# The sum over the inner units: GpSimd products and two reductions, or sixteen VectorE instructions in four chains

## The edit

GpSimd's products and the tile hw_ffn go. VectorE takes the 16 slices of h_ffn (128 x 128 each) one after the other, each with its column of W2 as a scalar for every partition: the first four are multiplied into four tiles g_part, the next twelve are multiplied and added to them in turn, so that each instruction waits for the one four places before it. Two adds and a third join the four parts in g_sum_sb. ScalarE's activations of the next block wait for VectorE's steps instead of GpSimd's products. Wout's raw weights are staged in a tile of their own.

```diff
@@ -138,8 +139,8 @@
         s_low = sb("s_low", [P, P])
         s_ffn = sb("s_ffn", [P, P])
         h_ffn = sb("h_ffn", [P, INNER, P])
-        hw_ffn = sb("hw_ffn", [P, INNER, P])
-        g_half = [sb(f"g_half{i}", [P, P]) for i in range(2)]
+        stage = sb("stage", [P, KC, D])
+        g_part = [sb(f"g_part{i}", [P, P]) for i in range(CHAINS)]
         g_sum_sb = sb("g_sum_sb", [P, P])
         g_hi_sb = sb("g_hi_sb", [P, P], F32R)
         g_parts = sb("g_parts", [P, TILES, P], F32R)
...
@@ -401,22 +402,6 @@
             def add_v_bias(b):
                 add_bias(b, v_turned, v_col, bv_col, v_ready)
 
-            def w2_products(b, i):
-
-                if isinstance(b, int):
-                    if b > 0:
-                        pool.wait_ge(g_halved, 2 * (b - 1) + i + 1)
-                else:
-                    pool.wait_ge(g_halved, (b - 1) * 2 + (i + 1))
-                if isinstance(b, int):
-                    pool.wait_ge(h_ready, 2 * b + i + 1)
-                else:
-                    pool.wait_ge(h_ready, b * 2 + (i + 1))
-                half = slice(HALF_I * i, HALF_I * i + HALF_I)
-                nc.gpsimd.tensor_tensor(hw_ffn[:, half], h_ffn[:, half],
-                                        w2_col[:, half].unsqueeze(2).to_broadcast([P, HALF_I, P]),
-                                        ALU.mult).then_inc(hw_ready, 1)
-
             def ln1_center(b):
 
                 wait_block(pool, ln1_sum, TILES, b)
...
@@ -473,13 +458,8 @@
                     ln1_factors(s + 1)
                 if live(s - 1):
                     normalise(s - 1)
-                if live(s - 3):
-                    w2_products(s - 3, 0)
                 if live(s):
                     add_bias(s, k_turned, k_col, bk_col, k_ready)
-                if live(s - 3):
-                    w2_products(s - 3, 1)
-                if live(s):
                     add_bias(s, q_turned, q_col, bq_col, q_ready)
                 if live(s + 2):
                     ln1_center(s + 2)
...
@@ -496,12 +476,8 @@
 
             def tail(e, f):
 
-                w2_products(e, 0)
                 ln2(f)
-                w2_products(e, 1)
                 x1_plus_bout2(f, f % 2)
-                w2_products(f, 0)
-                w2_products(f, 1)
 
             ln1_center(0)
             ln1_factors(0)
...
@@ -561,7 +537,7 @@
             def relus(b, i):
 
                 if not isinstance(b, int) or b > 0:
-                    wait_half(act, hw_ready, b - 1, i)
+                    act.wait_ge(g_step, (b - 1) * INNER + (HALF_I * i + HALF_I))
                 if i == 0:
                     wait_block(act, s_biased, TILES, b)
                 for n in range(HALF_I * i, HALF_I * i + HALF_I):
...
@@ -796,13 +772,25 @@
 
             def sum_hidden(b):
 
+                wait_block(dve, g_halved, 2, b - 1)
+                wait_block(dve, g_summed, 1, b - 1)
+                for n in range(INNER):
+                    if n % HALF_I == 0:
+                        wait_half(h_ready, b, n // HALF_I)
+                    part = g_part[n % CHAINS]
+                    if n < CHAINS:
+                        nc.vector.tensor_scalar(part[:, :], h_ffn[:, n, :], w2_col[:, n:n + 1], None,
+                                                ALU.mult).then_inc(g_step, 1)
+                    else:
+                        dve.wait_ge(g_step, b * INNER + (n - CHAINS + 1))
+                        nc.vector.scalar_tensor_tensor(out=part[:, :], in0=h_ffn[:, n, :], scalar=w2_col[:, n:n + 1],
+                                                       in1=part[:, :], op0=ALU.mult, op1=ALU.add).then_inc(g_step, 1)
+                wait_block(dve, g_step, INNER, b)
                 for i in range(2):
-                    wait_half(hw_ready, b, i)
-                    nc.vector.tensor_reduce(g_half[i][:, :],
-                                            hw_ffn[:, HALF_I * i:HALF_I * i + HALF_I].rearrange("p i t -> p t i"),
-                                            AX.X, ALU.add).then_inc(g_halved, 1)
+                    nc.vector.tensor_tensor(g_part[i][:, :], g_part[i][:, :], g_part[i + 2][:, :],
+                                            ALU.add).then_inc(g_halved, 1)
                 wait_block(dve, g_halved, 2, b)
-                nc.vector.tensor_tensor(g_sum_sb[:, :], g_half[0][:, :], g_half[1][:, :], ALU.add).then_inc(g_summed, 1)
+                nc.vector.tensor_tensor(g_sum_sb[:, :], g_part[0][:, :], g_part[1][:, :], ALU.add).then_inc(g_summed, 1)
 
             def g_low(b):
```

More of the change, by code:

```diff
@@ L55 @@
 DEPTH = 3
+CHAINS = 4
 UNROLL = 2
@@ L149, in preln_block @@
         wq_raw = h_ffn[:, :, :].rearrange("p i t -> p (i t)").rearrange("p (c n) -> p c n", c=KC)
-        wo_raw = hw_ffn[:, :, :].rearrange("p i t -> p (i t)").rearrange("p (c n) -> p c n", c=KC)
+        wo_raw = stage[:, :, :]
         wu_raw = x1b[0][:, :, :].rearrange("p t d -> p (t d)").rearrange("p (h two d) -> p h two d", two=2, d=DH)
@@ L237, in preln_block @@
         h_ready = sem("h_ready")
-        hw_ready = sem("hw_ready")
+        g_step = sem("g_step")
         g_halved = sem("g_halved")
```

## What the kernel has to compute

```python
def _L0_ffn_ref(x, Win, bin_, W1, b1, W2, b2, Wout, bout):   # M = 64, INNER = 16
    s = jnp.einsum('btd,dm->btm', x, Win) + bin_
    h = jax.nn.relu(s[..., None] * W1 + b1)
    g = jnp.einsum('btmh,mh->btm', h, W2) + b2
    out = jnp.einsum('btm,md->btd', g, Wout) + bout
    return out

x = x + _L0_attn_ref(_layernorm(x), Wq, bq, Wdown, bdown, Wup, bup, Wout, bout)
x = x + _L0_ffn_ref(_layernorm(x), Win, bin_, W1, b1, W2, b2, Wout, bout)
```

## Baseline

| | |
|---|---|
| time, median of 3 runs | 1011.19 us (1008.51 to 1011.38) |
| span of the profiled execution | 1004.8 us |
| VectorE (DVE) busy | 913.8 us, 91% |
| TensorE (PE) busy | 846.3 us, 84% |
| GpSimd (POOL) busy | 657.3 us, 65% |
| ScalarE (ACT) busy | 623.3 us, 62% |
| chain that ended last | DVE 46%, PE 40%, issue 8%, ACT 4%, POOL 1% |
| largest group on the chain | DVE g_half L801, 11% |
| GpSimd's products, L416 | 64 of 1901 ns, 121.7 us |
| VectorE's reductions, L801 | 64 of 1988 ns, 125.1 us |

### Its profile

One profiled execution on the slowest core, in us unless ns is written; L12 is line 12 of the kernel. 1 busy time (PEld: TensorE's weight loads), 2 busy tenths in 40 slices (PEclk: granted clock), 3 DMA queues, 4 the chain that ended last, 5 costly groups with the idle time before them and its releaser, 6 DMA issues.

```text
span 1004.8 us, 20852 instructions
## 1 busy us (share of the span) xinstructions
PE 846.3 (84%) x7552; PEld 702.5 (70%) x7552; DVE 913.8 (91%) x1325; ACT 623.3 (62%) x1416; POOL 657.3 (65%) x589
## 2 busy tenths in 40 slices
PE   4798988888998888898888899888899888889653
PEld 3677877777777777787777787777777777778542
DVE  5799999999999999999999999999999999999854
ACT  5646775566675666666656667656667656655554
POOL 4667766776765676666676675667676667667442
PEclk9899999899988998989989998998999988999875
DMA  8431322322322331322331232233132223122101
GB/s 226 116 101 49 95 73 87 95 58 68 94 79 79 93 87 41 91 86 76 89 94 46 80 94 73 86 92 89 36 94 89 74 88 94 32 74 74 53 21 42
DMA packets 36110, 80.54 MB, mean 80 GB/s; under 512 B 13424, under 2 KB 13936, under 8 KB 36080
## 3 DMA queue, kind: packets, MB, share of 16 engines
q1 hardware_dynamic: 36080, 80.14, 27.6%
HBM read 38.17 MB, written 16.78 MB: 55 GB/s over the span
## 4 chain that ended last, share of the span: by engine, by line
DVE 46%; PE 40%; issue 8%; ACT 4%; POOL 1%; DMA 0%; DVEq 0%; POOLq 0%; ACTq 0%
DVE g_half L801 11%; PE ps L947 10%; PE ps L977 9%; DVE v_col L716 6%; DVE q_col L716 6%; PE ps L960 6%; PE ps L1048 5%; DVE k_col L716 4%; DVE x L823 4%; PE ps L928 4%; DVE v_rows L744 3%; PE ps L988 3%; DVE oT_lo L699 3%; DVE pT L785 2%; DVE g_parts L812 2%
## 5 line engine op out<-in xcount | busy, mean ns | idle before, releaser
L568 ACT ACTIVATE h_ffn<-s_ffn,b_col,w_col 128x128 f32<-128x128 f32 x512 | 201.1, 481 | 1.6 <-DVE s_ffn L794 0.8
L416 POOL TENSOR_TENSOR hw_ffn<-h_ffn,w_col 128x1024 f32<-128x1024 f32 x64 | 121.7, 1901 | 60.7 <-ACT h_ffn L568 60.7
L440 POOL TENSOR_TENSOR prob<-prob,p_rsum 128x512 f32<-128x512 f32 x64 | 66.7, 1063 | 122.8 <-DVE p_rsum L779 122.8
L1048 PE MATMUL ps<-w2o_hi,g_parts 128*128 128x512 f32 x64 | 40.2, 628 | 115.7 <-DVE g_parts L812 112.1
L801 DVE TENSOR_REDUCE g_half<-hw_ffn 128x128 f32<-128x1024 f32 x64 | 125.1, 1988 | 6.5 <-POOL hw_ffn L416 6.5
L609 ACT ACTIVATE g_hi_sb<-g_sum_sb,b_col 128x128 fp32r<-128x128 f32 x32 | 12.9, 402 | 171.9 <-DVE g_sum_sb L805 171.8
L1048 PEld LDWEIGHTS ps<-w2o_hi,g_parts 128*128 128x128 f32 x64 | 17.3, 271 | 127.3 <-DVE g_parts L812 120.9
L947 PE MATMUL ps<-k_diag,q_col 128*32 128x128 f32 x2048 | 100.7, 378 | 0.7 <-issue 0.7
L947 PEld LDWEIGHTS ps<-k_diag,q_col 128*32 128x32 f32 x2048 | 85.1, 154 | 20.8 <-issue 17.3
L398 POOL TENSOR_TENSOR k_col<-k_col,bk_col 128x1024 f32<-128x1024 f32 x32 | 77.3, 2416 | 16.0 <-DVE k_col L716 16.0
L387 POOL TENSOR_TENSOR rstd<-mean_var,eps 128x2 f32<-128x2 f32 x32 | 6.2, 194 | 119.0 <-DVE mean_var L710 119.0
(11 more groups left out here) (115 smaller groups left out, 2411.7 us busy)
## 6 DMA issues: line engine op xcount, KB each, us to landing
x_tok<-in_L_attn_x_dram SPq DMA_DIRECT2D x32, 512.0 KB, 4.4
k_diag<-k_col SPq DMA_DIRECT2D x128, 128.0 KB, 2.4
x_res<-in_L_attn_x_dram SPq DMA_DIRECT2D x32, 512.0 KB, 5.1
out_dram<-out_tok SPq DMA_DIRECT2D x32, 512.0 KB, 3.0
p_diag<-pT SPq DMA_DIRECT2D x256, 32.0 KB, 1.9
h_ffn<-in_L_attn_Wq_dram SPq DMA_DIRECT2D x1, 1024.0 KB, 8.2
hw_ffn<-in_L_attn_Wout_dram SPq DMA_DIRECT2D x1, 1024.0 KB, 7.5
x1b<-in_L_attn_Wup_dram SPq DMA_DIRECT2D x1, 512.0 KB, 6.0
```

The costliest lines, as they stand in the source:

```text
L416: nc.gpsimd.tensor_tensor(hw_ffn[:, half], h_ffn[:, half], w2_col[:, half].unsqueeze(2).to_broadcast([P, HALF_I, P]), ALU.mult).then_inc(h ...
L440: nc.gpsimd.tensor_tensor(prob[:, t], prob[:, t], p_rsum[:, t, :].unsqueeze(2).to_broadcast([P, QUAD * R, H]), ALU.mult).then_inc(p_ready, 1)
L568: last = nc.scalar.activation(h_ffn[:, n, :], s_ffn[:, :], ACT.Relu, bias=b1_col[:, n:n + 1], scale=w1_col[:, n:n + 1])
L1048: last = nc.tensor.matmul(ps[:, BANK_OT + t, :], g_parts[:, t, :], w2o[w][:, :], start=(w == HI), stop=(w == LO))
```

## Forecast, written ahead of the run

Bound: a loop through VectorE and TensorE. 450.4 + 1.1 (multiplies) + 2.2 (wait) + 4.4 (multiply-and-adds) + 0.9 (adds) = 459.0 against 455.8: 3.2 us a block, about 100 us in all; 1105 us, between 1050 and 1138.

## Measured

The edit cost 5.9% of the run time.

The changed kernel takes 1069.39 us (median of 4 runs, 1069.11 to 1070.06) against 1009.85 us before (4 runs): 1.0587 times as long, 95% interval 1.0563 to 1.0611, or 59.5 us more. The span of the profiled execution is 1067.3 us.

A forecast was written before the change was run, and what follows sets the result against it.

The forecast's parts named there:

- Whatever the sum gains or loses counts in every block: VectorE's `sum_hidden`, on the chain to TensorE through g_parts: time added there is added to each of the 32 blocks.
- A VectorE instruction with two tensors in SBUF waits while GpSimd works: In the sum, beside GpSimd's bias adds: two-input instructions are held back; the multiply-and-adds wait 2.2 us a block.
- The plain multiplies, with one tensor input, are not held: First four instructions of VectorE's new sum: estimated 0.27 us each, 1.1 us together, ending near 451.5.
- Twelve multiply-and-adds at 0.37 us take 4.4 us: VectorE's new sum: priced from g_low's multiply-and-add, 0.348 us for one and 0.73 us for two, so no overlap.

## Review

### Why the prediction was right

The forecast was 1105 us, between 1050 and 1138; the kernel took 1069.39. The direction and the main cause held. One kind of instruction was said not to wait and did, and the size was too large by more than half: 94 us were forecast (1105 against 1011) and 59.5 measured.

**The main cause.** The changed sum of the hidden units is slower mainly because VectorE's small instructions do not run beside GpSimd's bias adds for q and v, while the two long reductions that they replace did. Before, the reductions ran under GpSimd's q and v adds, and only the last small add waited. Afterwards the very first of the sixteen instructions waits for the q add, the third for the whole v add (2.41 us in one block, 0.27 with nothing beside it), and the twelve multiply-and-adds all come behind that. Per block the stretch from the end of the last turn (transpose) of v to the next function of VectorE is 7.52 us, against 5.32 before. With the q and v adds cut to almost nothing in both kernels it is 4.65 and 3.91 us, and the times are 953.9 and 939.0 us. So of the 59.5 us the instructions' own work is about 15, and by difference the other 45 or so come from the holding. With the v add alone moved to the end of GpSimd's list, the changed kernel took 1012.15 us, as much as the kernel before, and its stretch 5.39 us. But the same move took the kernel before to 942.71 us and 3.93 us. So the holding is in both kernels, and the change adds to it: 0.74 us a block for the q add, which held nothing before, and 0.74 us more for the v add (2.13 against 1.39).

Point by point:

- *Whatever the sum gains or loses counts in every block.* Right. VectorE is busy 92% of the span of the changed kernel; between the two kernels the rest of a block is unchanged (11.99 and 11.91 us from the instruction that hands the sum to TensorE, g_parts, to the start of the next feed-forward part, s_ffn), and the block grew by 2.1 us where the sum grew by 2.2.
- *A VectorE instruction with two tensors in SBUF waits while GpSimd works.* Right, and the reading of the 1.58 us add was the right clue: with the v add moved, the same add in the kernel before took 0.29 us. Near the end of the changed kernel, at 1040.95 us, a multiply-and-add met another of GpSimd's adds and took 1.87 us instead of 0.34. The Trainium skill, SBUF — State Buffer, section "SBUF: two separate sides", says that an instruction of GpSimd takes the port pair it shares with VectorE whole, and that the later one stands still until it is free; the traces agree on the standing still: in one block of the changed kernel the third multiply started at 479.16 and was done at 481.57, 0.09 us after GpSimd's v add ended at 481.48.
- *The plain multiplies, with one tensor input, are not held.* Wrong. They were: the first by the q add, the third by the v add, so that their mean was 931 ns instead of 279. The reductions with one tensor input were not held (3.97 us for two beside the q add, 3.92 us with the q and v adds cut to almost nothing), so the number of inputs alone does not sort the instructions. The same section of that page names a second kind that contends, an instruction of VectorE in a mode that uses two ports; that the multiply is one fits the rows, but no run changed that about it. The mistake cost little here: by the forecast the multiply-and-adds behind them would have waited for the end of the same v add, 3.3 us after the v turn (453.7 against 450.4), and the v add did end then (481.48 against 478.16).
- *Twelve multiply-and-adds at 0.37 us take 4.4 us.* This is the term that was mis-sized: 1.2 us a block, 38 us over 32 blocks, as much as the forecast lay too high (1105 against 1069). They took 3.23 us, 0.264 us from one start to the next, although one by itself lasts 0.34 us: they overlap. The price came from the two multiply-and-adds that make the low part of the sum (0.73 us), which do not overlap, in either kernel. Those write to partitions 64 and up and read from 0 and then from 64; the twelve all keep to the same partitions. The Trainium skill, VectorE: DVE Perf Modes, section "Two Vector instructions with no wait between them", says that an instruction whose input or output starts in another group of 32 partitions than the last one's starts only when all earlier ones are done; the rows agree (0.38 against 0.26 us a start), though no run here changed the partitions alone. With 3.2 in place of 4.4 us the sum of the forecast comes to 2.0 us a block instead of 3.2, and the measured stretch from the v turn to the end of the sum grew by 2.2.
- *Not in the forecast: TensorE's clock.* It hardly touched this result (0.909 and 0.901 granted), because TensorE already lost its clock around this pause before the change. Of the blocks in the middle of the run it came back at 1.2 GHz in 18 of 26 before and in all 25 after, and in the other 8 the clock fell a little later; from its return to s_ffn the granted clock was 0.82 on average in both kernels. So the longer pause added nothing in this part.

### What to carry to other kernels

When work is moved from GpSimd to VectorE, ask which VectorE instructions run beside GpSimd's and whether they can: here long reductions ran beside GpSimd's adds, and so did the subtraction of the maximum, which reads one tensor in PSUM and one in SBUF (691 to 694 ns in all 64 cases, with GpSimd's 2.4 us adds running beside it in the middle of the run), while two-tensor adds and plain multiplies out of SBUF stood still. An instruction that takes 1.6 us with a minimum of 0.29 us is a wait in disguise, and moving the GpSimd instruction whose end it shares may be worth more than the change itself: here that one move brought the kernel before from 1010 to 943 us. For the price of a chain of small instructions take the distance between starts from a row whose operands lie in the same partitions, and not the duration or a pair that changes them: here 0.26 us against 0.34 and 0.38.

### What was not expected of the hardware

TensorE's clock went with the length of one short pause in each block, but not as a step at one length. In one block of the kernel before, the matmuls behind a pause of 3.49 us ran at 1.2 GHz (0.63 us each); in one block with GpSimd's v add moved, those behind a pause of 2.19 us ran at 2.4 GHz (0.39 us each). Over the middle of the run the part of the block that TensorE leads took 10.95 us with the v add moved in the kernel before, 11.99 us without the move, and 12.40 us where the products were kept on GpSimd beside the sixteen instructions and the pause was 7.5 us. So 1.39 us taken from VectorE's sum gave back 2.43 us a block. The Trainium skill, TensorE: Matmul & The Clock Gate, Part 1, says that the half clock is what an idle TensorE falls to and that activity lifts it; in the kernel before the windows agree (granted 1.00 up to 457.5 us, within the pause, 0.50 from 457.8 to 460, and 1.00 again from 464).

The length of the pause does not settle it alone. In the kernel before, with 3.4 to 3.6 us of pause in every block, TensorE came back at 1.2 GHz in 18 of 26 blocks and at 2.4 GHz in 8. With the v add moved, a pause of 2.3 us in every other block was followed by 1.2 GHz, and 2.19 us in the others by 2.4 GHz. And the changed kernel, with 5.7 us of pause, had a TensorE part of 11.91 us, no longer than the kernel before. What else decides it was not tested.
